# Last node normalisation, residual, layer norm, projections and target scores as one software pipeline on packed columns

### What is the reference?

```python
h = _bn(x @ W, g, b)                 # last layer of three: no relu behind it
x1 = _layernorm(x + h)               # (v - mean) / sqrt(var + 1e-5), over 128 features
h2 = (x1 @ W_node.T).reshape(N, 4, 32)
att = sum(concat([h2[src], h2[tgt], e]) * a)   # source part, target part, edge part
...
out = _layernorm(x1 + attention(h2, att))
```

### What was edited?

Both blocks become one. With C = I - 1/P the centring matrix and `proj` the 132 + 4 projected columns, one product of the turned sum with `[C, C proj]` (264 columns) gives centred rows, projections and both kinds of scores at once; they are scaled by the reciprocal root afterwards. Teams of 256 nodes (25 of them) pass the engines in fixed orders. `x` is loaded into `h_nodes` during the last `second_product`. GpSimd clears all of `flat` at the start, and `mid` after the last sum; VectorE's clearing at the start of `attention` is gone. The four target scores of a row are transposed back on TensorE and copied, ahead of the next product.

```diff
+                        if layer == LAYERS - 1:
+                            load_x(sp)
...
-                            nc.scalar.activation(slot_f[:, s, :], fblk(mid, b), ACT.Identity, bias=bn_shift[:, :],
...
-                        norm_factors(link, NT, var_ready)
...
+        TEAM = 2
+        NTEAM = -(-HI // TEAM)
+        PACKED = P + ROW + HEADS
+        # vector
+                        nc.vector.tensor_scalar(centred[:, 0:P], ident[:, :], -1.0 / P, None, ALU.add).then_inc(centre_set, 1)
+                        fold_norm(dve, 2, LAYERS - 1, NWIDE, var_ready, std_ready, chain, folded)
+                        def add_x(g):
+                            dve.wait_ge(x_turned, g + 1)
+                            dve.wait_ge(normed, g * TEAM * P // WIDE + 1)
+                            after(dve, product, g - 2)
+                            nc.vector.tensor_tensor(summed_turned[:, g % 3, 0:width(g)], mid[:, team_of(g)],
+                                                    bank[6 + g % 2][:, 0:width(g)], ALU.add).then_inc(added, 1)
+                        def count(g):
+                            dve.wait_ge(product, g + 1)
+                            ... bn_stats of each tile's first P columns in the bank, then_inc(counted)
+                        def average(g):   ... bn_aggr of each tile -> averaged
+                        def widen(g):     ... tensor_scalar: variance + 1e-5 -> widened
+                        def invert(g):    ... waits rooted; reciprocal -> inverted
+                        for i in range(NTEAM + 2):
+                            if i < NTEAM:
+                                add_x(i)
+                            if 0 <= i - 1 < NTEAM:
+                                count(i - 1)
+                            if 0 <= i - 2:
+                                invert(i - 2)
+                            if 0 <= i - 1 < NTEAM:
+                                average(i - 1)
+                                widen(i - 1)
+        # scalar
+                        def root(g):      ... waits widened; Sqrt -> rooted
+                        def scale(g):     ... waits inverted; for each tile, 264 columns from the bank
+                                ins = nc.scalar.activation(packed_rows[0:n, g % 4, k, :], bank[b % 6][0:n, 0:PACKED],
+                                                           ACT.Identity, scale=rstd[0:n, b, :])
+                        def keep(g):      ... waits turned; copies 4 x 256 scores to tgt_score
+                        norm_wide(0, ACT.Identity).then_inc(normed, 1)
+                        for i in range(NTEAM + 4):
+                            ... norm_wide of the next 512 nodes, in every second i
+                            if 0 <= i - 3 < NTEAM:
+                                keep(i - 3)
+                            if 0 <= i - 1 < NTEAM:
+                                root(i - 1)
+                            if 0 <= i - 2 < NTEAM:
+                                scale(i - 2)
+        # tensor
+                        def project(g):
+                            pe.wait_ge(added, g + 1)
+                            after(pe, kept, g - 2)
+                            for k, b in enumerate(tiles(g)):
+                                n = count_of(b)
+                                ins = nc.tensor.matmul(bank[b % 6][0:n, 0:PACKED], summed_turned[:, g % 3, k * P:k * P + n],
+                                                       centred[:, :], start=True, stop=True)
+                            ins.then_inc(product, 1)
+                        def turn_scores(g): ... waits scaled; transposes the 4 target scores of each tile
+                        for i in range(NTEAM + 3):
+                            if i < NTEAM:
+                                turn_x(i)
+                            if 0 <= i - 3:
+                                turn_scores(i - 3)
+                            if 0 <= i - 1 < NTEAM:
+                                project(i - 1)
+        # gpsimd
+                        pool.memset(flat[:, :], 0.0)
+                        pool.wait_ge(x_turned, 1)
+                        pool.memset(tgt_score[:, N:NP], 0.0)
+                        pool.wait_ge(added, NTEAM)
                         pool.memset(mid[:, :], 0.0)
-                        pool.memset(tgt_score[:, N:NP], 0.0)
-                        pool.memset(flat[:, NT * P:2 * NP], 0.0)
+        # sync: for each team one store to x1_rows and one to att_rows, after scaled
...
-                        nc.vector.memset(flat[:, 0:NT * P], 0.0).then_inc(sums_cleared, 1)
...
-        to_rows(xn)
-        layer_norm(xn)
+        rows_and_scores()
```

More of the change, by code:

```diff
@@ L222, in gnn_program, with load_x @@
         weight_words = edge_weight.rearrange("(e o) -> e o", o=1)
+        def load_x(sp):
+            sp.dma_start(h_nodes[:, 0:HI - 1, :], x[0:(HI - 1) * P, :].rearrange("(h p) d -> p h d", p=P)).then_inc(x_in, 16)
+            sp.dma_start(h_nodes[0:NLAST, HI - 1, :], x[(HI - 1) * P:, :]).then_inc(x_in, 16)
         def gather_run(pool, s):
@@ L394, in _ @@
                 sp.dma_start(base_bc[:, :], row[:, 0:GP].broadcast_to([P, GP])).then_inc(s_baseld, 16)
-                sp.dma_start(h_nodes[:, 0:HI - 1, :], x[0:(HI - 1) * P, :].rearrange("(h p) d -> p h d", p=P)
-                             ).then_inc(x_in, 16)
-                sp.dma_start(h_nodes[0:NLAST, HI - 1, :], x[(HI - 1) * P:, :]).then_inc(x_in, 16)
+                load_x(sp)
             @block.scalar
@@ L1175, in _ @@
                                          allow_slow_non_contiguous=True).then_inc(deg_landed, 16)
-                        if layer < LAYERS - 1:
+                        if layer == LAYERS - 1:
+                            load_x(sp)
+                        else:
                             wide = sp.value_load(wide_int[0:1, 0:1], min_val=0, max_val=1)
@@ L1388, in norm_factors, with rows_and_scores, tiles, alike @@
             nc.vector.tensor_tensor(t, r, t, ALU.add).then_inc(var_ready, 1)
-        TGT = 256
-        def layer_norm(xn):
-            with phase() as new:
[L1395 to L1398, removed]
+        TEAM = 2
+        NTEAM = -(-HI // TEAM)
+        PACKED = P + ROW + HEADS
+        centred = cut(0, PACKED, of=scratch)
+        summed_turned = cut(0, 3, TEAM * P)
+        packed_rows = cut(3 * TEAM * P, 4, TEAM, PACKED)
+        def rows_and_scores():
+            def tiles(g):
+                return range(g * TEAM, min(g * TEAM + TEAM, HI))
+            def alike(g):
+                got = [(b, b + 1) for b in tiles(g)]
+                if len(got) == TEAM and count_of(got[-1][0]) == P:
+                    got = [(got[0][0], got[-1][1])]
+                return got
+            def width(g):
+                return sum(count_of(b) for b in tiles(g))
+            def team_of(g):
+                return slice(g * TEAM * P, g * TEAM * P + width(g))
+            with phase() as new:
+                var_ready, std_ready, chain, folded = new("var_ready"), new("std_ready"), new("chain"), new("folded")
+                centre_set, centre_made, weights_set = new("centre_set"), new("centre_made"), new("weights_set")
+                normed, x_turned, added, product = new("normed"), new("x_turned"), new("added"), new("product")
+                counted, averaged, widened, rooted, inverted = (
+                    new(n) for n in "counted averaged widened rooted inverted".split())
+                scaled, turned, kept = new("scaled"), new("turned"), new("kept")
+                stored = new("stored", 4)
                 with nc.Block() as block:
@@ new lines, in count, with average @@
+                        def count(g):
+                            dve.wait_ge(product, g + 1)
+                            for b in tiles(g):
+                                n = count_of(b)
+                                ins = nc.vector.bn_stats(stats[0:n, b, :], bank[b % 6][0:n, 0:P])
+                            ins.then_inc(counted, 1)
+                        def average(g):
+                            dve.wait_ge(counted, g + 1)
+                            for b in tiles(g):
+                                n = count_of(b)
+                                ins = nc.vector.bn_aggr(row_mean[0:n, b % 4, :], stats[0:n, b, :])
+                            ins.then_inc(averaged, 1)
@@ new lines, in widen, with invert @@
+                        def widen(g):
+                            dve.wait_ge(averaged, g + 1)
+                            for b, end in alike(g):
+                                n = count_of(b)
+                                ins = nc.vector.tensor_scalar(ln_tmp[0:n, b:end, :], row_mean[0:n, b % 4:b % 4 + end - b, 1:2],
+                                                              1e-5, None, ALU.add)
+                            ins.then_inc(widened, 1)
+                        def invert(g):
+                            dve.wait_ge(rooted, g + 1)
+                            for b, end in alike(g):
```

(115 more changed lines are left out.)

### What did one profiled run look like?

One profiled execution on the slowest core, in us unless ns is written; L12 is line 12 of the kernel. 1 busy time (PEld: TensorE's weight loads), 2 busy tenths in 40 slices (PEclk: granted clock), 3 DMA queues, 4 the chain that ended last, 5 costly groups with the idle time before them and its releaser, 6 DMA issues. The chain is left out here.

```text
span 4567.2 us, 102890 instructions
## 1 busy us (share of the span) xinstructions
PE 3941.5 (86%) x36229; PEld 3628.3 (79%) x36229; DVE 2882.6 (63%) x10455; ACT 1964.0 (43%) x5235; POOL 2419.3 (53%) x2496
## 2 busy tenths in 40 slices
PE   2999999999699997999965888888888888888887
PEld 2899999999699996999953777777777776777776
DVE  5788888888511114111144777777777777777777
ACT  3444444444300003000031666666666666666665
POOL 3201101010177771777702777777777777777775
PEclk6999999999899998999976999999999999999998
DMA  4334343433577773777713333333333333333332
GB/s 145 146 149 169 151 148 150 166 153 144 193 285 290 299 285 144 279 298 288 297 63 83 83 87 84 85 87 84 86 85 85 85 83 84 87 85 87 83 86 61
DMA packets 234969, 665.91 MB, mean 146 GB/s; under 512 B 74098, under 2 KB 173627, under 8 KB 218456
## 3 DMA queue, kind: packets, MB, share of 16 engines
q1 hardware_dynamic: 150328, 488.87, 28.6%
q0 software_dynamic: 80048, 169.85, 14.8%
q10 hardware_dynamic: 4080, 0.54, 0.1%
HBM read 485.58 MB, written 173.48 MB: 144 GB/s over the span
## 5 line engine op out<-in xcount | busy, mean ns | idle before, releaser
L635 POOL DMA_INDIRECT arena<-att_rows,idx_all x1612 | 1556.8, 966 | 567.2 <-issue 490.9
L693 PE MATMUL bank<-arena 128*128 128x128 f32 (+1 forms) x12250 | 1574.2, 281 | 12.0 <-issue 12.0
L693 PEld LDWEIGHTS bank<-arena 128*128 128x128 f32 x12250 | 1448.6, 193 | 12.5 <-issue 12.5
L635 POOL DMA_INDIRECT work<-h_rows,idx_all x752 | 711.3, 946 | 529.9 <-DMA h_rows<-arena 285.5
L1086 ACT COPY arena<-bank 128x392 f32<-128x392 f32 x782 | 380.8, 487 | 609.9 <-PE bank L1002 608.0
L2010 PE MATMUL bank<-work,arena 128*128 128x128 f32 x3224 | 521.0, 311 | 97.0 <-ACT work L1904 92.8
L1002 PE MATMUL bank<-work 128*128 128x100 bf16 x9375 | 531.3, 209 | 67.6 <-DVE work L830 43.6
L2010 PEld LDWEIGHTS bank<-work,arena 128*128 128x128 f32 x3224 | 439.8, 212 | 188.1 <-ACT work L1904 187.3
L1002 PEld LDWEIGHTS bank<-work 128*128 128x128 bf16 x9375 | 484.9, 98 | 91.2 <-DVE work L830 56.6
L830 DVE TENSOR_TENSOR work<-work,scratch 128x1600 bf16<-128x1600 bf16 x588 | 546.8, 986 | 0.0
L775 DVE TENSOR_TENSOR scratch<-scratch,bank 128x32 f32 x188 | 35.5, 189 | 755.8 <-PE bank L784 755.8
(11 more groups left out here) (224 smaller groups left out, 6428.1 us busy)
## 6 DMA issues: line engine op xcount, KB each, us to landing
arena<-adjacency SPq DMA_DIRECT2D x76, 3136.0 KB
adjacency<-arena SPq DMA_DIRECT2D x49, 3136.0 KB
scratch<-in_edge_attr SPq DMA_DIRECT2D x402, 128.0 KB
arena<-att_rows,idx_all POOLq DMA_INDIRECT x1612
work<-h_rows,idx_all POOLq DMA_INDIRECT x752
h_rows<-arena SPq DMA_DIRECT2D x24, 256.0 KB
att_rows<-work SPq DMA_DIRECT2D x25, 128.9 KB
work<-in_x SPq DMA_DIRECT2D x25, 125.0 KB
```

What stands on the lines that cost most here:

```text
L635: pool.indirect_dma_start(out=out_rows[:, j, 0:width], out_offset=None, in_=table, in_offset=bass.IndirectOffsetOnAxis(ap=chunk_idx[:, j:j ...
L693: ins = nc.tensor.matmul(agg_bank[b % 2][:, 0:n], h_nodes[:, i, :], source[:, i, 0:n], start=(i == 0), stop=(i == last))
```

### How fast was the old version?

| | |
|---|---|
| median of 3 runs | 4569.68 us |
| the profiled execution: time / span | 4568.94 us / 4567.2 us |
| busy share PE / DVE / ACT / POOL | 86% / 63% / 43% / 53% |
| granted TensorE clock, mean | 0.94 |
| chain that ended last: POOL L635 (gathers of the attention) | 34%, "issue" 11% |

### What was expected?

The prediction took the attention as bound by gathers that wait for the stored tables. Teams 117, clearing 10 and the rest 13 made 140 us against 122, 18 us slower: 4588 us, between 4565 and 4604.

### Faster or slower?

About level: a run takes 0.25% less time than it did.

The changed kernel takes 4559.18 us (median of 9 runs, 4552.15 to 4562.44). The kernel before took 4569.68 us beside it (9 runs, 4564.62 to 4578.01). The ratio is 0.9975, with a 95% interval of 0.9965 to 0.9985: some 10.5 us faster. The forecast was 4588 us.

A forecast was written before the change was run, and what follows sets the result against it.

The forecast's parts named there:

- The clock: TensorE in the new pipeline: granted about 1.2 GHz as in an old 57% busy stretch, so 4.7 us a team.
- The pieces of a team: One team's products 2.0, statistics 0.55, small steps 0.7, root 0.3, scalings 0.8, turned scores 0.5, hand-overs 0.3: 5.0 us at 1.2 GHz.
- The ring itself: New pipeline's orders: product waits on turned scores, scaling, root and statistics of neighbouring teams, so each team costs the whole chain.
- GpSimd's clearing: Head of the stage: clearing 12,564 columns holds a VectorE tensor_scalar, putting about 10 us ahead of the first fold.
- The few more that were expected at the end: End of the stage: GpSimd's clearing there costs a few more us, beyond the about 10 at its head.
- VectorE's clearing at the head of the attention: Start of the attention: it runs beside the gathers, so taking it away should be worth nothing.
- The stores of before: Old block pair: taken as a measured 122 us up to the first gather, with no term for its stores' pace.
- The row that it cited for the clock: Profile row of an old stretch, TensorE 57% busy and granted 0.50, used to choose 4.7 us for a team.
- The sum: Whole stretch to the first gather: 117 + 10 + 13 = 140 us against 122, so 18 us slower.
- 13 for the rest: Stage outside the teams and the hold: fold and filling 4, last team 3, last stores 6 us.
- The opposite case that the prediction named: Stage at 2.4 GHz, small VectorE steps not held: 25 x 3.9 + 13 = 111 us, 4559 us; faster had chance 0.15.

### Why was the prediction wrong?

**The main cause of the outcome.** The kernel became 10.5 us faster because its old second block was paced by its own stores, and the change took them off the path. Those were 50 stores of 125 partitions. They moved 6.5 MB at about 90 GB/s with 0.36 of the DMA engines busy, steadily for some 69 of the block's 74 us; VectorE waited 29.1 us for them, and the attention began 13 us after the last copy, some 3 us after the last transfer. Call the stretch from the first work behind the last norm to the first gather the stage. It was 122.0 us long and became 107.5. Two runs changed the stores alone. With each store of the old kernel cut into 112 and 13 partitions, and nothing else changed, its stage fell to 107.5 us too, and the kernel to 0.9967 of its time (the whole change gave 0.9975). With the stores of the changed kernel made 125 partitions wide again, its stage took 110.1 us, the ratio was 0.9965, no worse, and a team of 256 nodes still took 3.33 us. So where stores are slow the new structure is worth 12 us of the stage, and where they are faster it is worth nothing: one pipeline stores from its first teams on, where the old kernel stored only in its second half. That both structures reach the same 107.5 us is chance, since they are made of other pieces.

In the steady stores of 125 partitions 0.36 of the DMA engines were busy, at 83 to 108 GB/s; split into 112 and 13, the share swung between 0 and 9 tenths in slices of 0.25 us, at up to 258 GB/s, and stores of 128 partitions reached 297. By the Trainium skill, "DMA: Bandwidth & Descriptors", section "Why a DMA increments its semaphore by 16 and not by 1", a transfer uses the largest number of engines, up to 16, that divides the slowest dimension of both its sides: 16 for 128 partitions, and by an estimate from that rule 5 for 125 and 16 for 112. By that rule, the trace agrees: 5 of 16 would be 0.31, near the 0.36 measured. The profile doesn't tell the engines apart, so their number itself is not shown.

**The clock, wrong: the step that failed most.** The prediction took 4.7 us for a team, since an old stretch with TensorE 57% busy was granted 0.50, and so it forecast 117 us of teams where 87.5 were measured. In the changed kernel the clock rose to 1.00 with the third team, behind 5 us in which TensorE was busy for 4.6, and stayed there with TensorE busy 45% of the time. A share of busy time in one stretch at the low level didn't tell what another pattern is granted. With the dense opening removed, a team took 4.40 us at 0.50 and 3.32 at 1.00, and the clock still rose after five teams. So the clock was worth 1.08 us a team, and 23 us over the 21 turns at 1.00, which is an estimate. Had it stayed low, the stage would by that have taken 130 us, and the change would have been slower, as forecast; no run kept it low. By the Trainium skill, "TensorE: Matmul & The Clock Gate", section "What's actually happening", the granted clock follows how busy TensorE has been; the rise behind the dense opening agrees.

**The pieces of a team, each a little too large.** The pieces that the prediction lists add up to 5.15 us, and it wrote 5.0. At 1.2 GHz 4.40 was measured; at 2.4 GHz it had 3.9 and 3.32 was measured. Two products took 1.06 us as expected. The steps on VectorE from statistics to the widened variance took 1.0 us and not 1.25; root and scaling together took 0.94 and not 1.1; the turned scores held the next product back by 0.21 and not by 0.5. In the timeline an instruction starts before the record of the last one ends (the reciprocal at 2392.98, while the statistics' record runs to 2393.05), so starts are to be subtracted, not durations added.

**The ring itself, right.** The prediction said that a team costs the whole chain from product through statistics, root and scaling to the turned scores, because TensorE turns old scores ahead of the next product. With the two swapped a team took 2.11 us, the stage 80.4 us, and the kernel 4531.65 us beside 4573.14 of the kernel before. The change left 27 us in that order.

**GpSimd's clearing, right.** About 10 us were laid to GpSimd's clearing at the head of the stage, which holds VectorE. The record shows 10.60 us, and with the clearing in the block before the stage took 97.1 us, 10.4 less, and the kernel 4548.61 us beside 4573.14. The few more that were expected at the end, but stood in no term of the sum, were 2 us: one tensor_scalar took 2.19 us beside the second clearing, and 0.17 elsewhere. The old stage had paid a like hold, 4.78 + 4.68 us, in its block of factors.

**VectorE's clearing at the head of the attention, right.** It was called worth nothing, and the attention took 2075.9 us before and 2076.8 after.

**The stores of before, left out.** The prediction took the old stage as 122 us and never asked what paced it. That did no harm to the sum, which compared a built-up new length with a measured old one. But it hid why a structure with every pass overlapped would win. The row that it cited for the clock has a busy share of 0.36 of DMA too, there for the loads of 125 partitions in the first block; the stores of the second block ran at the same share.

**The sum.** Forecast were 117 us of teams, 10 held and 13 for the rest, 140 us in all. Measured were 87.5, 10.7 and 9.3, 107.5 us in all. Of the miss of 32 us, 29.5 lie in the teams, and the rest in a shorter start and end. The clock alone doesn't make it up: with the prediction's own 3.9 us a team the stage is 120.5 us, only 1.5 under the old one, and only the smaller pieces of a team bring the gain. The opposite case that the prediction named, 4559 us with the high clock and no hold by the clearing, met the measured time, but by luck: its stage was 111 us, with 3.9 us a team and nothing held, where 107.5 were measured, with 3.5 a team on the mean and 10.7 held.

**Open.** Why an old stretch with TensorE 57% busy stayed at 0.50 for 20 us, and the changed pipeline without its dense opening, 68% busy, rose after about the same time, no run here tells.

### What carries over to other kernels?

Before a new structure is priced, ask what paces the old one. Here a DMA share that stayed flat at 0.36 for a whole block, while VectorE waited for stores, was the sign, and a split of each store in two gave as much as the rewrite. In a pipeline with fixed orders, walk once around each ring that a semaphore closes over two orders and try the other order: here that was 1.2 us for each of 25 teams. Price TensorE at both clocks, and put the difference into the range unless a row of like pattern settles it.

### What did the runs show of the hardware that was not expected?

- Stores of 125 partitions ran at 83 to 108 GB/s with 0.36 of the DMA engines busy; stores of 128 partitions reached slices of 297 GB/s.
- The granted clock stayed 1.00 with TensorE busy 8.95 of 20 us. It fell to 0.50 near 2462, after TensorE had been idle from 2459.08 to 2461.04, and before the 4 us of idle that GpSimd's second clearing caused from 2462.6 on.
- GpSimd's clearing of 12,564 columns held a tensor_scalar for its full 10.6 us. It didn't slow the statistics: thirteen took 8.61 us with and without it. Nor did the clearing of 6282 columns hold an addition of two 125x50 tiles from SBUF in the old block: 0.25 us beside it.
- The last team has 106 nodes, and its stores of 106 partitions ran at 24 to 44 GB/s, with a tenth of the DMA engines. They are a part of the 6.3 us between the last team and the attention.
